# A relational graph layer on one core: a small first source transfer, one raw chunk and one late chunk on SyncE, the weights on ScalarE's queue

## The chip, the cores and the metric

One core of a Trainium2 chip. The metric is the device time of one launch in microseconds (us); the kernel before takes 3051.82 us (median of three runs, 3049.64 to 3067.2). Engines are named as in the profile: PE (TensorE matmul) and PEld (its weight load), DVE (VectorE), ACT (ScalarE), POOL (GpSimd), SP (SyncE). An engine's name with a q behind it is its sequencer, which issues DMAs and waits.

## What is computed

There are 12500 nodes with 256 features and 212500 edges sorted by destination, each with one of 8 types. Every node's row is normalized over its features and passed through a ReLU; every edge fetches the row of its source node, multiplied by the matrix of its type, and the results are summed by destination; a loop matrix, a bias and the input are added.

```python
def reference(x, src, dst, edge_type_8, weight, h_bias, loop_weight):
    h = jnp.maximum(_layernorm(x, axis=-1), 0.0)
    hx = jnp.einsum('ni,rio->rno', h, weight)
    msg = hx[edge_type_8, src]
    agg = jax.ops.segment_sum(msg, dst, num_segments=12500)
    return x + agg * 0.5 ** 0.5 + h_bias + (h @ loop_weight) * 0.5 ** 0.5
```

## The kernel before, in words

**Stages.** First a table of the normalized rows is written to DRAM: 13 groups of rows (`LN_GROUPS + 1`, eight rows to each of 128 partitions, the last one smaller). SP loads a group of x into one of three buffers (line 324, and from the fourth on only once the group three before it has been scaled, line 323), DVE takes statistics (line 628) and scales, ACT scales and rounds (lines 492, 498) and stores to the table (line 478). Then the main loop runs over 1661 chunks of 128 edges, in 98 steps of K = 17 chunks (12 in the last), one step for each tile of 128 destination nodes. For a chunk the rows of its 128 sources must lie in SBUF; PE multiplies them by a one-hot matrix (line 1032), DVE adds the result into a ring of node sums (line 831) and makes the one-hot of the chunk 17 further on (line 757). Between chunks PE multiplies finished tiles by the weights (line 964), and DVE and ACT write them out. After the last chunk come the products of the last tile (line 957), which wait until every chunk is added, then one DVE instruction (line 804) and the last store.

**Who fetches a chunk's rows.** There are four kinds of chunk.
- The last chunk of each of the first 96 steps is a raw one (`is_raw`): POOL gathers its rows of x, not of the table, by one indirect DMA each (line 415), while the table is still being made. They are normalized in place later.
- 36 chunks are SP's (`sync_chunks`, three in every eight steps). `fetch_rows` of SP loads 32 row offsets into registers (line 347) and issues 32 DMAs of one row, 1 KB each (line 352), four times over. It has three buffers: chunk j waits until PE has used chunk j - 3 (line 344).
- 23 chunks are ACT's (`scalar_chunks`), fetched in the same way (line 545), 32 rows in a tile's turn.
- The other 1506 are POOL's, from the table, one indirect DMA each (line 426), in 15 buffers; before every fourth one POOL waits until PE has used the buffers that it is about to fill (line 424).

PE takes the chunks strictly in order, so a chunk that has not landed holds everything behind it.

**Order of the queues around the change.** SP's program is: sources in two parts (512 columns, line 319, and the rest after the second load of x, line 326), the loads of x, the lists of destinations and types between them, a wait for the whole table (line 334), the five weight and bias transfers (lines 336 to 339), the flag that picks the main path (line 373), a wait for the offsets list (`list_ready`), then its 36 chunks and a last wait for the stores (line 379). POOL waits for the first sources, gathers the 96 raw chunks, waits for the table and begins with the table's chunks. ACT, after the table, clears the ring (line 578), fetches the first two own tiles and the first tile of x, and scales the first raw group (`scale_raw(0)`). PE waits for the weights at step 2 and DVE at step 3. The offsets of SP's and ACT's chunks are made once: DVE splits the listed sources (lines 877 to 884), PE transposes them, DVE scales them (line 890).

The chunk numbered 1659 (`E_CHUNKS - 2`) is the one before the last; POOL fetches it in the kernel before. The second branch of each engine (`Else`) serves other edge lists and does not run here.

Of the kernel before, what the change touches and what calls it, by code (L numbers as in the profile page):

```python
# [4 lines left out]
def relational_graph_layer(nc, x, src, dst, etype, weight, h_bias, loop_weight, out, edge_chunks):  # L5
# [3 lines left out]
    i32 = mybir.dt.int32  # L9
    ALU = mybir.AluOpType  # L10
# [3 lines left out]
    P = 128  # L14
    N, D = x.shape
    R = weight.shape[0]
    C = dst.shape[1]
    E_CHUNKS = edge_chunks
    TILES = -(-N // P)
    STEPS = TILES  # L20
    K = C // STEPS
    K_LAST = E_CHUNKS - (STEPS - 1) * K
    H = D // P
# [22 lines left out]

    RAW_GROUPS = 12
    RAW = RAW_GROUPS * G
    FIRST_SOURCES = 512

    SYNC_K = K // 2
    SYNC_STEPS = [range(3, STEPS - 1, 8), range(6, STEPS - 1, 8), range(8, STEPS - 1, 8)]
# [23 lines left out]

    table = nc.dram_tensor("h_table", (N, 2 * D), fp16, kind="Internal").ap()

    table_bytes = table.rearrange("n d -> (n d)").bitcast(mybir.dt.uint8).rearrange("(a b) -> a b", a=1)

    sync_steps = sorted(s for steps in SYNC_STEPS for s in steps)
    sync_chunks = [K * s + SYNC_K for s in sync_steps]
    list_ranges = [(K * steps[0] + SYNC_K, K * steps.step, len(steps)) for steps in SYNC_STEPS]
    scalar_chunks = [K * s + SCALAR_K for s in SCALAR_STEPS]
    list_ranges.append((K * SCALAR_STEPS[0] + SCALAR_K, K * SCALAR_STEPS.step, len(SCALAR_STEPS)))
    listed = [a + d * i for a, d, n in list_ranges for i in range(n)]
    LISTED = len(listed)

    ctx = ExitStack()
    with ctx:  # L90
        def sb(name, shape, dt):
            return ctx.enter_context(nc.sbuf_tensor(name, shape, dt))
# [4 lines left out]
        def sem(name):  # L97
            return ctx.enter_context(nc.semaphore(name))
# [19 lines left out]
        ident = sb("ident", [P, P], fp16)  # L118
        index_now = sb("index_now", [P, 1], i32)
        rows = sb("rows", [P, NB + SB + AB, 2 * D], fp16)  # L120
        list_low = sb("list_low", [P, LISTED], i32)
        list_parts = sb("list_parts", [P, 2, LISTED], fp16)
        row_offsets = sb("row_offsets", [LISTED, P], i32)
# [62 lines left out]
        s_split = sem("split_ready")  # L186
        s_tab = [sem(f"table_stored{i}") for i in range(2)]
        s_nodes = sem("edges_nodes_loaded")
        s_src = [sem(f"edges_sources_loaded{i}") for i in range(2)]
        s_steps = sem("edges_steps_loaded")  # L190
        s_raw = [sem(f"raw_rows_landed{g}") for g in range(RAW_GROUPS)]
        raw_onehot_ready = sem("raw_onehot_ready")
        s_key_room = sem("general_room_free")
        s_types = sem("edges_types_loaded")
# [89 lines left out]
        def chunks_before(s):  # L284
            return min(K * s, E_CHUNKS)

        def raw_step(s):
            if s == 0:
                return 0
            g = (s + 4) // G  # L290
            return g if (s + 4) % G == 0 and 0 < g < RAW_GROUPS else None
# [24 lines left out]
        @block.sync  # L316
        def _(sp):

            sp.dma_start(src_i[:, 0:FIRST_SOURCES], src[:, 0:FIRST_SOURCES]).then_inc(s_src[0], 16)
            for i in range(LN_GROUPS + 1):  # L320
                n, g = group_rows(i)
                if i >= XB:
                    sp.wait_ge(s_norm, i - XB + 1)
                sp.dma_start(xg[0:n, i % XB, 0:g, :], x_group(i)).then_inc(s_x[i % XB], 16)
                if i == 1:
                    sp.dma_start(src_i[:, FIRST_SOURCES:], src[:, FIRST_SOURCES:]).then_inc(s_src[1], 16)
                if i == XB - 1:
                    sp.dma_start(dst_i, dst).then_inc(s_nodes, 16)
                    sp.dma_start(base_i[:, :], dst[0:1, :].broadcast_to([P, C])).then_inc(s_nodes, 16)
                    sp.dma_start(step_base[:, :], dst[0, :].rearrange("(s k) -> s k", k=K)).then_inc(s_steps, 16)  # L330
                if i == 5:
                    sp.dma_start(type_i, etype).then_inc(s_types, 16)
            for b in range(2):
                sp.wait_ge(s_tab[b], TAB_DONE[b])
            for h in range(H):
                sp.dma_start(w_sb[:, h, 0:R, :], weight[:, h * P:(h + 1) * P, :].rearrange("r p o -> p r o")
                             ).then_inc(s_w, 16)
                sp.dma_start(w_sb[:, h, R, :], loop_weight[h * P:(h + 1) * P, :]).then_inc(s_w, 16)
            sp.dma_start(bias_b[:, :], h_bias.broadcast_to([P, D])).then_inc(s_w, 16)

            def fetch_rows(j):
                b = j % SB
# [31 lines left out]
            with sp.If(unfit < 1):  # L374
# [3 lines left out]
                for b in range(2):  # L378
                    sp.wait_ge(stored[b], 16 * ((TILES + 1 - b) // 2))
            with sp.Else():  # L380
                sp.wait_ge(s_zeros, 2)
                for i in range(ZERO_DMAS):
                    a, b = i * ZERO_ROWS, min(SUM_ROWS, (i + 1) * ZERO_ROWS)
                    sp.dma_start(sums_table[a:b, :].rearrange("(p j) d -> p (j d)", p=P),
                                 zeros_row[:, 0:(b - a) // P * D]).then_inc(g_zeroed, 16)
                sp.wait_ge(g_added, 16 * E_CHUNKS)
                general_tile(0, P)
                general_x_tile(0, P)
                with sp.Fori(0, TILES - 2) as t:
                    general_tile(t + 1, P)  # L390
                    general_store(t, P)
                    general_x_tile(t + 1, P)
                general_tile(TILES - 1, LAST)
                general_store(TILES - 2, P)
                general_x_tile(TILES - 1, LAST)
                general_store(TILES - 1, LAST)
                sp.wait_ge(stored[0], 16 * TILES)

        @block.gpsimd
        def _(pool):  # L400
# [6 lines left out]
            nc.gpsimd.affine_select(out=ident[:, :], in_=ident[:, :], compare_op=ALU.not_equal, fill=1.0,  # L407
                                    base=0, pattern=[[-1, P]], channel_multiplier=1).then_inc(s_const, 1)

            pool.wait_ge(s_src[0], 16)  # L410
            for r in range(RAW):
                c = K * r + K - 1
                if c >= FIRST_SOURCES and c - K < FIRST_SOURCES:
                    pool.wait_ge(s_src[1], 16)
                nc.gpsimd.indirect_dma_start(  # L415
                    out=raw[:, r, :], out_offset=None, in_=x[:, :],
                    in_offset=bass.IndirectOffsetOnAxis(ap=src_i[:, c:c + 1], axis=0),
                ).then_inc(s_raw[r // G], 16)
# [18 lines left out]
            with pool.Else():  # L437
                pool.wait_ge(g_prep, 1)
                for g in range(RAW_GROUPS):
                    pool.wait_ge(s_raw[g], 16 * G)  # L440
                nc.gpsimd.memset(ident32, 0.0).then_inc(s_const, 1)
                nc.gpsimd.memset(before, 1.0).then_inc(s_const, 1)
                nc.gpsimd.iota(spill, [[0, 1]], base=SPILL, channel_multiplier=1,
# [22 lines left out]
        def _(act):  # L466
# [36 lines left out]
            def scale_raw(g):  # L503
                i = LN_GROUPS + 1 + g
                deviation(i)
                act.wait_ge(s_scale, i + 1)
                act.wait_ge(s_raw[g], 16 * G)
                for j in range(G):
                    last = nc.scalar.activation(raw[:, G * g + j, :], raw[:, G * g + j, :], ACT.Relu,  # L509
                                                bias=shift[:, i % 2, j:j + 1], scale=rstd[:, i % 2, j:j + 1])  # L510
                last.then_inc(s_norm, 1)

            def clear_tile(t):
                act.wait_ge(out_ready, t + 1)
                nc.scalar.copy(ring[:, :, ring_slot(t):ring_slot(t) + P],  # L515
                               zeros[:, :].unsqueeze(1).broadcast_to([P, HR, P])).then_inc(cleared, 1)

            def own_tile(t):
                n = P if t < TILES - 1 else LAST
# [53 lines left out]
            with act.If(unfit < 1):  # L573
# [6 lines left out]
                for t in range(2):  # L580
                    own_tile(t)
                own_x_tile(0)
                scale_raw(0)
                act.wait_ge(list_ready, 1)
                for t in range(TILES - 2):
# [17 lines left out]
            with act.Else():  # L603
                for b in range(2):
                    act.wait_ge(s_tab[b], TAB_DONE[b])
                nc.scalar.copy(stage[:, :, :], zeros[:, :].unsqueeze(1).broadcast_to([P, HR, P])).then_inc(s_zeros, 1)
                act.wait_ge(s_src[0], 16)
                act.wait_ge(s_src[1], 16)
                general_chunk(0)
                with act.Fori(1, E_CHUNKS) as c:  # L610
                    general_chunk(c)
                general_stage(0)
                with act.Fori(1, TILES) as t:
                    general_stage(t)

        @block.vector
        def _(dve):
# [113 lines left out]

            def first_zeros():
                nc.vector.memset(zeros[:, :], 0.0).then_inc(s_zeros, 1)

            pieces = {
                0: first_zeros, 1: places, 2: steps_ahead, 3: lambda: place_range(0, ALU.max),
# [23 lines left out]
            def raw_statistics(g, k):  # L760
                i = LN_GROUPS + 1 + g
                if 1 <= k <= G:
                    if k == 1:
                        dve.wait_ge(s_raw[g], 16 * G)
                        dve.wait_ge(s_var, i)
                    last = row_statistics(k - 1, raw[:, G * g + k - 1, :])
                    if k == G:
                        link(last)
                        variances(i)
                if k == G + 1:  # L770
                    scales(i)
# [98 lines left out]
                dve.sem_inc(g_target, 1)  # L870

            def split_sources():
                dve.wait_ge(s_src[0], 16)
                dve.wait_ge(s_src[1], 16)
                first = 0
                for a, d, n in list_ranges:
                    nc.vector.tensor_scalar(list_low[:, first:first + n], src_i[:, a:a + d * (n - 1) + 1:d],
# [250 lines left out]
```

## Time and profile before

| | us |
|---|---|
| median of three runs | 3051.82 |
| the three runs | 3067.2, 3051.82, 3049.64 |
| profiled execution | 3030.25 |
| its span, first to last instruction | 3028.5 |
| busy in the span: PE / PEld / DVE / POOL / ACT | 1716.7 / 1295.3 / 1301.7 / 1518.2 / 344.8 |

The profiled execution is one launch with the hardware profiler on; all durations below come from it, on a clock that starts with its span. Busy time counts instructions that an engine executes; what a sequencer issues or waits for is not in it, so SP has no busy time at all although it issues 4608 row transfers. The mean granted clock of PE is 0.777 of full speed. The table is made in the first 205 us; the rest is the main loop.

### The profile page before, as it was taken

To read this page: it belongs to the slowest core of one execution; us is meant where nothing else is said; L and a number is where in the kernel's file an instruction comes from. 1 tells how busy PE (TensorE), PEld (TensorE's weight loads), DVE (VectorE), ACT (ScalarE), POOL (GpSimd) and SP (SyncE) were. 2 spreads that over 40 slices of the span, in tenths; PEclk is the share of its full clock that TensorE was granted. 3 is DMA by queue.
4 is the path that set the end of the run, shared out by engine and by line. 5 is a ranking of instruction groups with operands and counts; after the bars stand their busy time and mean duration, and the time that the engine had idled before them with its cause. 6 is when DMAs were issued, how large, how long until landed. Compare 5 with 4: busy or idle time off the path is not lost.

```text
span 3028.5 us, 45671 instructions
## 1 busy us (share of the span) xinstructions
PE 1716.7 (57%) x10568; PEld 1295.3 (43%) x10568; DVE 1301.7 (43%) x4144; ACT 344.8 (11%) x427; POOL 1518.2 (50%) x1610
## 2 busy tenths in 40 slices
PE   0005746756656656665665565665664665665666
PEld 0003534535444544444444453443553543444555
DVE  3354533534443543443433453543543543443443
ACT  2350100100100100100100100100100100010000
POOL 7426545545444554554554454554554544554552
PEclk9998777777877777777786787776777777777778
DMA  7453322333232332332332232332332332332332
GB/s 253 155 209 91 104 77 84 99 86 90 83 89 81 95 92 76 93 95 70 89 94 80 83 102 77 91 95 75 95 94 70 99 89 78 89 97 72 99 96 57
DMA packets 141489, 290.71 MB, mean 96 GB/s; under 512 B 38542, under 2 KB 86026, under 8 KB 138142
## 3 DMA queue, kind: packets, MB, share of 16 engines
q0 software_dynamic: 76896, 210.08, 24.3%
q10 hardware_dynamic: 49922, 54.25, 5.5%
q1 hardware_dynamic: 14396, 23.45, 2.5%
q8 instruction: 84, 1.38, 0.2%
q14 instruction: 191, 1.56, 0.2%
HBM read 262.02 MB, written 25.60 MB: 95 GB/s over the span
## 4 chain that ended last, share of the span: by engine, by line
SPq 56%; issue 34%; PE 3%; DVE 2%; DMA 2%; another core or an unknown queue 2%; ACT 1%; DVEq 0%; ACTq 0%
SPq L352 48%; SPq L347 7%; PE psum L964 2%; PE psum L1032 1%; DMA room<-x 1%; DMA rows<-h_table 1%; DVE stats L628 1%; ACT psum L492 1%; DMA h_table<-room 0%; DVE room L831 0%; PE psum L957 0%; DVE mv L635 0%; DVE root L660 0%; DVE rstd L662 0%
## 5 line engine op out<-in xcount | busy, mean ns | idle before, releaser
L426 POOL DMA_INDIRECT rows<-h_table,src_i x1506 | 1425.4, 946 | 1451.5 <-PE psum L1032 786.6
L831 DVE TENSOR_TENSOR room<-room,psum 128x256 f32 x1661 | 694.8, 418 | 1528.3 <-PE psum L1032 858.5
L964 PE MATMUL psum<-w_sb,room 128*128 128x256 f32 x3104 | 1157.6, 496 | 164.2 <-issue 99.1
L1032 PE MATMUL psum<-onehot,rows 128*128 128x128 f16 x6260 | 720.1, 244 | 924.2 <-DMA rows<-h_table 450.7
L1032 PEld LDWEIGHTS psum<-onehot,rows 128*128 128x128 f16 x6260 | 521.4, 110 | 1233.2 <-DMA rows<-h_table 465.8
L964 PEld LDWEIGHTS psum<-w_sb,room 128*128 128x128 f32 x3104 | 676.3, 247 | 263.5 <-issue 140.9
L757 DVE TENSOR_SCALAR onehot<-lane,base_i 128x128 f16<-128x128 f16 x1565 | 432.8, 277 | 67.3 <-DVE room L831 2.5
L515 ACT COPY room<-zeros 128x2048 f32<-128x2048 f32 x94 | 178.5, 1899 | 2283.2 <-DVE result L785 1109.2
L969 PE MATMUL psum<-w_sb,own_hT 128*128 128x256 f32 x384 | 122.0, 399 | 2.9 <-issue 2.8
L1073 PE MATMUL psum<-unfit_p,ones 128*1 128x6 f32 x2 | 0.2, 170 | 195.2 <-DVE room L670 195.2
L415 POOL DMA_INDIRECT raw<-x,src_i x96 | 91.8, 957 | 31.1 <-issue 28.9
L1073 PEld LDWEIGHTS psum<-unfit_p,ones 128*1 128x1 f32 x2 | 0.1, 80 | 195.1 <-issue 195.1
L1014 PE MATMUL psum<-raw_onehot,raw 128*128 128x128 f32 x384 | 65.8, 287 | 17.8 <-issue 14.0
L1014 PEld LDWEIGHTS psum<-raw_onehot,raw 128*128 128x128 f32 x384 | 60.9, 195 | 27.5 <-issue 18.7
L969 PEld LDWEIGHTS psum<-w_sb,own_hT 128*128 128x128 f32 x384 | 59.5, 194 | 4.7 <-issue 4.3
L492 ACT ACTIVATE psum<-room,shift,rstd 128x256 f32<-128x256 f32 (+1 forms) x98 | 49.1, 553 | 34.7 <-remote 17.6
L509 ACT ACTIVATE raw<-raw,shift,rstd 128x256 f32<-128x256 f32 x96 | 48.5, 587 | 16.0 <-issue 9.2
L550 ACT COPY own_hT<-psum 128x256 f32<-128x256 f32 x96 | 35.2, 367 | 96.9 <-remote 71.3
L935 PE MATMUL psum<-ident,own 128*128 128x128 f16 x392 | 45.4, 249 | 0.0
L785 DVE TENSOR_TENSOR result<-result,bias_b 128x256 f32<-128x256 f32 x97 | 41.8, 431 | 3.3
L782 DVE SCALAR_TENSOR_TENSOR result<-psum,own_x 128x256 f32<-128x256 f32 x97 | 40.5, 418 | 0.0
L628 DVE BATCH_NORM_STATS2 stats<-raw 128x6 f32<-128x256 f32 x96 | 40.3, 420 | 0.0
(64 smaller groups left out, 252.6 us busy)
## 6 DMA issues: line engine op xcount, KB each, us to landing
rows<-h_table SPq DMA_DIRECT2D x4608, 1.0 KB
rows<-h_table ACTq DMA_DIRECT2D x2944, 1.0 KB
rows<-h_table,src_i POOLq DMA_INDIRECT x1506
own<-h_table ACTq DMA_DIRECT2D x97, 128.0 KB
own_x<-x ACTq DMA_DIRECT2D x97, 128.0 KB
out<-result ACTq DMA_DIRECT2D x97, 128.0 KB
room<-x SPq DMA_DIRECT2D x12, 1024.0 KB
h_table<-room ACTq DMA_DIRECT2D x12, 1024.0 KB
```

The source lines that it names most:

```text
L347: _, start = nc.values_load_multi_w_load_instructions(row_offsets[q:q + 1, p:p + SYNC_LOAD], engines=[mybir.EngineType.SP], min_val=0, max ...
L352: sp.dma_start(rows[p + i:p + i + 1, NB + b, :].bitcast(mybir.dt.uint8), table_bytes[:, bass.ds(start[i], ROW_BYTES)]).then_inc(sync_lande ...
L415: nc.gpsimd.indirect_dma_start(out=raw[:, r, :], out_offset=None, in_=x[:, :], in_offset=bass.IndirectOffsetOnAxis(ap=src_i[:, c:c + 1], a ...
L426: nc.gpsimd.indirect_dma_start(out=rows[:, q % NB, :], out_offset=None, in_=table[:, :], in_offset=bass.IndirectOffsetOnAxis(ap=src_i[:, c ...
L492: last = nc.scalar.activation(hp[0:n, b, j, :], xg[0:n, i % XB, j, :], ACT.Relu, bias=shift[0:n, b, j:j + 1], scale=rstd[0:n, b, j:j + 1])
L515: nc.scalar.copy(ring[:, :, ring_slot(t):ring_slot(t) + P], zeros[:, :].unsqueeze(1).broadcast_to([P, HR, P])).then_inc(cleared, 1)
L757: nc.vector.tensor_scalar(onehot[:, c % K, :], lane[:, :], slot[:, c:c + 1], None, ALU.is_equal).then_inc(onehot_ready, 1)
L831: nc.vector.tensor_tensor(window, window, sum_of(c).rearrange("p (a w) -> p a w", w=W), ALU.add).then_inc(added, 1)
L964: nc.tensor.matmul(ps_out[:, 0:D], nodes[:, m, :], w_sb[:, h, r, :], start=(m == 0), stop=False)
L969: last = nc.tensor.matmul(ps_out[:, 0:D], own_nodes[:, h, :], w_sb[:, h, R, :], start=False, stop=(h == H - 1))
L1014: last = nc.tensor.matmul(sum_of(c)[:, h * P:(h + 1) * P], raw[:, s, h * P:(h + 1) * P], raw_onehot[:, :], start=True, stop=True)
L1032: last = nc.tensor.matmul(sum_of(c)[:, h * P:(h + 1) * P], now[:, part * D + h * P:part * D + (h + 1) * P], onehot[:, k, :], start=(part = ...
```

## The change

Four edits. The sources come in three parts, of 64 columns, 448 columns and the rest, the first two ahead of the loads of x. The last raw chunk (number 95 of the 96, `LATE_RAW`) leaves POOL: SP loads its 128 sources into one partition, DVE multiplies them by the row size, and SP fetches the 128 rows of x one by one, 16 behind each of the loads of x number 5 to 12. The five weight and bias transfers move from SP, after the table, to ACT, after the first own tiles. Chunk 1659 moves from POOL to SP, as its 37th, behind the other 36.

```diff
-    FIRST_SOURCES = 512
+    SOURCE_PARTS = [0, 64, 512, C]
+    LATE_RAW = RAW - 1
+    LATE_RAW_CHUNK = K * LATE_RAW + K - 1
+    LATE_ROWS = 16
...
-    sync_chunks = [K * s + SYNC_K for s in sync_steps]
+    sync_chunks = [K * s + SYNC_K for s in sync_steps] + [E_CHUNKS - 2]
...
+    list_ranges.append((E_CHUNKS - 2, 1, 1))
...
         def _(sp):
-            sp.dma_start(src_i[:, 0:FIRST_SOURCES], src[:, 0:FIRST_SOURCES]).then_inc(s_src[0], 16)
+            def source_part(i):
+                a, b = SOURCE_PARTS[i:i + 2]
+                sp.dma_start(src_i[:, a:b], src[:, a:b]).then_inc(s_src[i], 16)
+
+            def late_raw_rows(p):
+                _, start = nc.values_load_multi_w_load_instructions(
+                    late_offsets[0:1, p:p + LATE_ROWS], engines=[mybir.EngineType.SP],
+                    min_val=0, max_val=(N - 1) * ROW_BYTES,
+                    skip_runtime_bounds_check_because="the sources of edges are nodes")
+                for i in range(LATE_ROWS):
+                    sp.dma_start(raw[p + i:p + i + 1, LATE_RAW, :].bitcast(mybir.dt.uint8),
+                                 x_bytes[:, bass.ds(start[i], ROW_BYTES)]).then_inc(s_late_raw, 16)
...
+            source_part(0)
+            source_part(1)
             for i in range(LN_GROUPS + 1):
                 n, g = group_rows(i)
                 if i >= XB:
                     sp.wait_ge(s_norm, i - XB + 1)
                 sp.dma_start(xg[0:n, i % XB, 0:g, :], x_group(i)).then_inc(s_x[i % XB], 16)
                 if i == 1:
-                    sp.dma_start(src_i[:, FIRST_SOURCES:], src[:, FIRST_SOURCES:]).then_inc(s_src[1], 16)
+                    source_part(2)
+                    with nc.allow_non_contiguous_dma(reason="one chunk of sources, 128 words"):
+                        sp.dma_start(late_src[:, :], src[:, LATE_RAW_CHUNK:LATE_RAW_CHUNK + 1].rearrange("p a -> a p")
+                                     ).then_inc(s_late, 16)
...
                 if i == 5:
                     sp.dma_start(type_i, etype).then_inc(s_types, 16)
+                    sp.wait_ge(late_ready, 1)
+                if 5 <= i < 5 + P // LATE_ROWS:
+                    late_raw_rows((i - 5) * LATE_ROWS)
             for b in range(2):
                 sp.wait_ge(s_tab[b], TAB_DONE[b])
-            for h in range(H):
-                sp.dma_start(w_sb[:, h, 0:R, :], weight[:, h * P:(h + 1) * P, :].rearrange("r p o -> p r o")
-                             ).then_inc(s_w, 16)
-                sp.dma_start(w_sb[:, h, R, :], loop_weight[h * P:(h + 1) * P, :]).then_inc(s_w, 16)
-            sp.dma_start(bias_b[:, :], h_bias.broadcast_to([P, D])).then_inc(s_w, 16)
...
         def _(pool):
-            pool.wait_ge(s_src[0], 16)
             for r in range(RAW):
+                if r == LATE_RAW:
+                    continue
                 c = K * r + K - 1
-                if c >= FIRST_SOURCES and c - K < FIRST_SOURCES:
-                    pool.wait_ge(s_src[1], 16)
+                for i, first in enumerate(SOURCE_PARTS[:-1]):
+                    if c >= first and c - K < first:
+                        pool.wait_ge(s_src[i], 16)
...
         def _(act):
+            def weights():
+                for h in range(H):
+                    act.dma_start(w_sb[:, h, 0:R, :], weight[:, h * P:(h + 1) * P, :].rearrange("r p o -> p r o")
+                                  ).then_inc(s_w, 16)
+                    act.dma_start(w_sb[:, h, R, :], loop_weight[h * P:(h + 1) * P, :]).then_inc(s_w, 16)
+                act.dma_start(bias_b[:, :], h_bias.broadcast_to([P, D])).then_inc(s_w, 16)
...
                 own_x_tile(0)
+                weights()
                 scale_raw(0)
...
         def _(dve):
             def first_zeros():
                 nc.vector.memset(zeros[:, :], 0.0).then_inc(s_zeros, 1)
+                dve.wait_ge(s_late, 16)
+                nc.vector.tensor_scalar(late_offsets[:, :], late_src[:, :], float(ROW_BYTES), None, ALU.mult
+                                        ).then_inc(late_ready, 1)
```

The waits of ACT and DVE on the last raw group are split to match (seven gathers and SP's 128 rows).

## Rows read from the trace of the kernel before

**Rows 1.** The page: the chain that ended last, shares of the span by engine.

```profile
SPq 56%; issue 34%; PE 3%; DVE 2%; DMA 2%; another core or an unknown queue 2%; ACT 1%; DVEq 0%; ACTq 0%
```

**Rows 2.** SP's rows and loads: count, ns min/median/max, first and last start.

```profile
L352 SPq DMA_DIRECT2D rows<-h_table x4608: 2/219/1517, 211.5 to 2984.6; - x192
L347 SPq TENSOR_LOAD <-row_offsets x144: 259/2118/2318, 209.5 to 2972.4; - x144
```

**Rows 3.** Who waited for whom: us in total, times, longest.

```profile
SPq L347 <- PE psum L1032: 37.9, 21, 2.2
...
PE psum L1032 <- DMA rows<-h_table: 450.7, 34, 27.6
...
POOL rows L426 <- PE psum L1032: 786.6, 165, 28.9
...
SPq L379 <- DMA out<-result: 42.9, 1, 42.9
```

**Rows 4.** SP's row transfers, two stretches, columns as in rows 2.

```profile
L352 SPq DMA_DIRECT2D rows<-h_table x11: 3/697/726, 215.0 to 230.6; - x11
...
L352 SPq DMA_DIRECT2D rows<-h_table x32: 31/220/497, 2974.8 to 2984.6; - x32
```

**Rows 5.** POOL's gathers from 211 to 2985 us, columns as in rows 2.

```profile
L426 POOL DMA_INDIRECT rows<-h_table,src_i x1495: 940/946/1107, 211.1 to 2974.7; - x187
```

**Rows 6.** The chain that ended last, 2965 to 3029 us: start, us, what.

```profile
2972.42 2.32 SPq L347
...
2984.60 1.21 DMA rows<-h_table
...
2989.12 1.81 PE psum L964 x4
...
3014.94 0.92 PE psum L964 x4
3015.86 0.86 PE psum L950 x4
...
3017.86 6.95 PE psum L957 x32
```

**Rows 7.** POOL's last gathers in order of time: start, us, idle before.

```profile
2993.03 0.94 POOL L426 DMA_INDIRECT rows<-h_table,src_i  x1 [17.43 <-PE psum L1032]
...
3000.53 0.95 POOL L426 DMA_INDIRECT rows<-h_table,src_i  x1 [0.30 <-issue]
```

**Rows 8.** PE by stretches at the end: us, busy, granted clock, DMA share, GB/s.

```profile
2985.80:2992.50 6.70, 6.65 (x31) 0.56 0.13 35
2993.00:3000.00 7.00, 6.81 (x63) 1.00 0.30 86
```

**Rows 9.** SP's first and last weight transfer, ACT's next instruction.

```profile
204.56 0.38 SPq L336 DMA_DIRECT2D w_sb<-weight  x1
...
207.94 0.61 SPq L339 DMA_DIRECT2D bias_b<-h_bias  x1
...
237.48 0.30 ACT L472 ACTIVATE std<-mv,eps 128x8 f32<-128x8 f32 x1 [24.10 <-issue]
```

**Rows 10.** POOL's raw gathers: the first in order of time, and all of them.

```profile
3.83 1.10 POOL L415 DMA_INDIRECT raw<-x,src_i  x1 [2.19 <-DMA src_i<-src]
...
L415 POOL DMA_INDIRECT raw<-x,src_i x96: 942/946/1876, 3.8 to 123.7; - x96
```

**Rows 11.** Rounds of the table stage: DVE's statistics, loads in the chain.

```profile
82.28 2.37 DVE L628 BATCH_NORM_STATS2 stats<-room 128x6 f32<-128x256 f32 x7
...
115.94 2.37 DVE L628 BATCH_NORM_STATS2 stats<-room 128x6 f32<-128x256 f32 x7
...
143.01 7.28 DMA room<-x
...
174.59 10.11 DMA room<-x
```

**Rows 12.** DVE's statistics of the third group, in order of time.

```profile
14.51 2.71 DVE L628 BATCH_NORM_STATS2 stats<-room 128x6 f32<-128x256 f32 x8
```

More of the change, by code:

```diff
@@ L77, in relational_graph_layer @@
     table = nc.dram_tensor("h_table", (N, 2 * D), fp16, kind="Internal").ap()
+    x_bytes = x.rearrange("n d -> (n d)").bitcast(mybir.dt.uint8).rearrange("(a b) -> a b", a=1)
     table_bytes = table.rearrange("n d -> (n d)").bitcast(mybir.dt.uint8).rearrange("(a b) -> a b", a=1)
     sync_steps = sorted(s for steps in SYNC_STEPS for s in steps)
-    sync_chunks = [K * s + SYNC_K for s in sync_steps]
+    sync_chunks = [K * s + SYNC_K for s in sync_steps] + [E_CHUNKS - 2]
     list_ranges = [(K * steps[0] + SYNC_K, K * steps.step, len(steps)) for steps in SYNC_STEPS]
@@ L120, in relational_graph_layer @@
         rows = sb("rows", [P, NB + SB + AB, 2 * D], fp16)
+        late_src = sb("late_src", [1, P], i32)
+        late_offsets = sb("late_offsets", [1, P], i32)
         list_low = sb("list_low", [P, LISTED], i32)
@@ L188, in relational_graph_layer @@
         s_nodes = sem("edges_nodes_loaded")
-        s_src = [sem(f"edges_sources_loaded{i}") for i in range(2)]
+        s_src = [sem(f"edges_sources_loaded{i}") for i in range(len(SOURCE_PARTS) - 1)]
         s_steps = sem("edges_steps_loaded")
         s_raw = [sem(f"raw_rows_landed{g}") for g in range(RAW_GROUPS)]
+        s_late = sem("late_sources_loaded")
+        late_ready = sem("late_offsets_ready")
+        s_late_raw = sem("late_raw_rows_landed")
         raw_onehot_ready = sem("raw_onehot_ready")
@@ L285, in chunks_before, with raws_gathered @@
             return min(K * s, E_CHUNKS)
+        def raws_gathered(g):
+            return G - 1 if g == LATE_RAW // G else G
         def raw_step(s):
@@ L317, in _ @@
         def _(sp):
-            sp.dma_start(src_i[:, 0:FIRST_SOURCES], src[:, 0:FIRST_SOURCES]).then_inc(s_src[0], 16)
+            def source_part(i):
[11 more added lines that the diff above has]
+                for h in range(H):
+                    sp.dma_start(w_sb[:, h, 0:R, :], weight[:, h * P:(h + 1) * P, :].rearrange("r p o -> p r o")
+                                 ).then_inc(s_w, 16)
+                    sp.dma_start(w_sb[:, h, R, :], loop_weight[h * P:(h + 1) * P, :]).then_inc(s_w, 16)
+                sp.dma_start(bias_b[:, :], h_bias.broadcast_to([P, D])).then_inc(s_w, 16)
+            source_part(0)
+            source_part(1)
             for i in range(LN_GROUPS + 1):
@@ L439, in _ @@
                 for g in range(RAW_GROUPS):
-                    pool.wait_ge(s_raw[g], 16 * G)
+                    pool.wait_ge(s_raw[g], 16 * raws_gathered(g))
+                pool.wait_ge(s_late_raw, 16 * P)
                 nc.gpsimd.memset(ident32, 0.0).then_inc(s_const, 1)
@@ L506, in scale_raw @@
                 act.wait_ge(s_scale, i + 1)
-                act.wait_ge(s_raw[g], 16 * G)
+                act.wait_ge(s_raw[g], 16 * raws_gathered(g))
+                if g == LATE_RAW // G:
+                    act.wait_ge(s_late_raw, 16 * P)
                 for j in range(G):
@@ L516, in clear_tile, with weights @@
                                zeros[:, :].unsqueeze(1).broadcast_to([P, HR, P])).then_inc(cleared, 1)
+            def weights():
+                for h in range(H):
+                    act.dma_start(w_sb[:, h, 0:R, :], weight[:, h * P:(h + 1) * P, :].rearrange("r p o -> p r o")
+                                  ).then_inc(s_w, 16)
+                    act.dma_start(w_sb[:, h, R, :], loop_weight[h * P:(h + 1) * P, :]).then_inc(s_w, 16)
+                act.dma_start(bias_b[:, :], h_bias.broadcast_to([P, D])).then_inc(s_w, 16)
             def own_tile(t):
@@ L582, in _ @@
                 own_x_tile(0)
+                weights()
                 scale_raw(0)
@@ L606, in _ @@
                 nc.scalar.copy(stage[:, :, :], zeros[:, :].unsqueeze(1).broadcast_to([P, HR, P])).then_inc(s_zeros, 1)
-                act.wait_ge(s_src[0], 16)
-                act.wait_ge(s_src[1], 16)
+                for part in s_src:
+                    act.wait_ge(part, 16)
                 general_chunk(0)
@@ L763, in raw_statistics @@
                     if k == 1:
-                        dve.wait_ge(s_raw[g], 16 * G)
+                        dve.wait_ge(s_raw[g], 16 * raws_gathered(g))
+                        if g == LATE_RAW // G:
+                            dve.wait_ge(s_late_raw, 16 * P)
                         dve.wait_ge(s_var, i)
@@ L872, in split_sources @@
             def split_sources():
-                dve.wait_ge(s_src[0], 16)
-                dve.wait_ge(s_src[1], 16)
+                for part in s_src:
+                    dve.wait_ge(part, 16)
                 first = 0
```

## The prediction

> **What bounds the kernel now.** I read the chain of waits first, then the instructions of the lines that it names, then who waited for whom, then the last 60 us. The chain lies to more than half on SP's sequencer [rows 1], an engine whose busy time is nil. Its lines show why: SP loads its first offsets at 209.5 us and issues its last row at 2984.6, with 4608 rows and 144 loads between [rows 2], and what waits are put down to its loads come to 37.9 us at most, none over 2.2 us, about the length of a load itself [rows 3]. SP never rests; it is the bound of the main loop. PE on the other side stood 450.7 us, 34 times, for exactly those rows, while POOL stood 786.6 us for PE [rows 3]: POOL has room, SP has none.
>
> What a row costs SP depends on POOL. While POOL hardly gathers, 32 rows start in 9.8 us, 0.315 us each; while it gathers back to back, 11 rows take 15.6 us, 1.56 us each [rows 4]. Over the loop: 2775.1 us, less 4608 x 0.315 = 1451.5 for rows, less 144 x 2.1 = 302.4 for loads, leaves 1021 us, spread over 1495 gathers [rows 2, 5]: a gather takes 0.68 us from SP. So a chunk given to SP costs it about 49 us and a chunk taken from POOL gives it 0.7 us back.
>
> The end: SP issues its last row at 2984.60, it lands after 1.21 us, PE runs the remaining 20 chunks and the last products, and the span ends 42.7 us later, at 3028.5 [rows 6]. SP waits 42.9 us with nothing to do [rows 3]. The question is whether a 37th chunk fits into that.
>
> **The 37th chunk.** A quarter of a chunk, a load and 32 rows, ran from 2972.42 to 2984.82 (2984.60 and one issue of 0.22), 12.4 us [rows 2, 6]. Four make 49.6 us. POOL's last gathers come in this time; in the kernel before there are seven, 1.25 us apart, from 2993.03 to 3000.53 [rows 7], and one of them is the chunk that moves: 6 x 0.68 = 4.1 us. Together 53.7 us from where SP ends now. Chunk 1659 is then due when PE reaches it at 3014.7, its four matmuls being 0.22 us ahead of the row at 3014.94 [rows 6], 30 us after SP's present end. It is over 20 us late, and PE, in order, stands in front of it. No buffer holds SP back: it needs the one of chunk 33, used long before. The landing adds 1.0 us after the last issue's end (1.21 less 0.22).
>
> Behind the chunk nothing is saved. From its matmuls to the end of the span the kernel before takes 3028.5 - 3014.7 = 13.8 us: 3.1 us of matmuls, 6.95 us of last products, then DVE and the store [rows 6]. But PE will have stood for some 20 us, and after SP's last stall it ran at a granted clock of 0.56, near the lower of its levels (1.2 of 2.4 GHz), for 6.7 us before it had 1.00 [rows 8]; four matmuls of line 964 took 1.81 us then against 0.92 later [rows 6]. The 3.1 us become 6.2, so 16.9 us. Bounds: 13.8, if the clock holds, and 23.9, if the last products run slow too. The gather that POOL loses gives nothing: POOL ended at 3001.5 [rows 7], 13 us ahead of PE.
>
> The Trainium skill (DMA: Bandwidth & Descriptors, section Issuing engines are not separate DMA queues) says that starting transfers from several engines saves only the sequencer's time to start them, which is usually small beside the transfer. Here it is the other way round: 49.6 us of issuing against 1.21 us of landing [rows 6]. By the page's "usually small" the 37th chunk would cost about its landing, hidden ahead of 3014.7, and the sum would be the gains below alone, 3048 us.
>
> **The weights.** SP's five issues, 204.56 to 208.55 [rows 9], go, so SP's first load comes 4.0 us earlier. What that is worth at the end depends on how many rows it makes: POOL starts to gather then, so at least 4.0/1.56 = 2.6 rows, which save 0.8 us where SP is free to run, and at most the whole 4.0. I take 2.5. On ACT they stand behind the own tiles and ahead of `scale_raw(0)`, whose first instruction comes at 237.48 after 24.1 us of idleness [rows 9]; that hides five issues (4.0 us on SP). Without that cover PE would get its first raw chunk 4.0 us later. PE's wait for them at step 2 is long after. The 37th entry of the offsets list (two more small DVE instructions) is hidden as well: SP can't use the list before the table is stored at 204.6.
>
> **The small first transfer.** POOL's first gather stood 2.19 us for its sources and started at 3.83 [rows 10]. A smaller transfer saves between nothing and those 2.2 us; I take 0.6, since the landing of one row, 1.21 us, is not free either [rows 6]. The first load of x comes one issue (about 0.4 us) later, hidden while POOL's gathers set the pace.
>
> **The raw chunk.** POOL's 96 raw gathers run back to back from 3.8 to 123.7 us, 1.26 us each [rows 10], and while they do the table stage crawls: statistics of one round start at 82.28, of the next at 115.94, 33.7 us apart; later loads of x come 7.9 us apart (143.01 to 174.59, four rounds) [rows 11]. One gather less ends that 1.25 us sooner; bounds are nothing and a whole slow round less a fast one, 25.8 us, which is a rival. SP's price: a load and 16 rows, 2.1 + 16 x 0.315 = 7.1 us, and 0.4 for the load of x in front, as for the first weights [rows 9]. Three batches fall into slow rounds of 33.7 us, where SP idles; four more stand in front of loads of x in fast rounds, 7.5 against 7.9 us. They just fit. An overrun would go straight through, as the landing of x, 7.28 us of a round, lies in the chain [rows 11]; I charge 0.5 us for all four (bounds 0 and 2). DVE's new wait for the late sources stands ahead of the third group's statistics, which began at 14.51 [rows 12] on a load that SP issues later than those sources; I count nothing, and a late landing would delay the whole table by itself. SP's wait at load 5 has that multiply 30 us behind it.
>
> **The sum.** Table stage 0.5 - 0.6 - 1.25 = -1.35, weights -2.5, together -3.9 us. SP then ends its 36th chunk at 2984.8 - 3.9 = 2980.9; plus 53.7, plus 1.0, plus 16.9 is 3052.5, against 3028.5: +24.0 us. The profiled execution took 3030.25 us, so 3054.3; the median of the runs stands 21.6 us over it, and the same change on the median gives 3075.8, say **3076 us**. With all bounds at their good end (gains 3.45 + 4.0, no price for gathers, 13.8 behind) it is +13, 3065; at the bad end (loss of 2 in the table, gain of 0.8, gathers leaving 5 rows in 7.5 us instead of 24, 6 us, and 23.9 behind) +38, 3090.
>
> **Rivals.** (a) The chunk at the end is hidden: 3048. It needs 128 rows in some 33 us with loads, under 0.2 us a row; against it stand all rows of SP, for it only the 42.9 us of idleness. 0.05. (b) One slow round of the table falls away, because the gathers' end moves to the other side of a step that waits: 25.8 us less, 3050. For it speaks how coarse the rounds are, against it that 1.85 us is little of 33.7. 0.09. Both together, or some gain in the loop that I don't see, would be faster by over 1%: 0.04. (c) Slower: rows issued while 1 MB of x is on its way cost 0.70 us, the median issue under POOL's gathers [rows 4], not 0.315. Then a batch takes 2.1 + 11.2 + 0.4 = 13.7 us, 5.8 over a fast round, at four loads of x: +23 us, 3099. It decides from 0.34 us a row upward. Against it: nothing slowed rows but gathers in the stretches I read, and those are over by then. 0.12. (d) That the small transfer brings POOL no earlier changes 0.6 us. The forecast has 0.65, and 0.05 is left for something slower that I don't see.
>
> About 1% (30 us: below 3021 or above 3082) is what a measurement here can tell from no change. The forecast lies at 0.8%; a fifth of its 0.65, its bad end, is over 3082, with (c) and the rest 0.29 slower. Faster 0.04, same 0.67. The range for 8 in 10 is 3049 to 3096: it leaves out (a), some of (b), the faster cases and the upper part of (c).
>
> **What would show it.** In the changed profile: SP's line 347 and 352 issue without rest to about 3035, 4736 rows in all; PE idles some 20 us in front of chunk 1659, put down to SP's rows, and the last products (32 matmuls) end 7 to 9 us after; POOL's last gather is at about 2997; SP's first load is at 205 or earlier; raw gathers end near 122; x loads in the fast rounds stay 8 us apart. The prediction falls if SP's last row is issued before 3015, if the 36th chunk ends more than 10 us away from 2981, or if fast rounds grow.

## The result

The changed kernel takes 3088.44 us (median of eleven runs, 3074.97 to 3105.52), the kernel before 3058.11 us in as many (3036.36 to 3068.36): a ratio of 1.0104, 95% interval 1.0072 to 1.0135. It is slower by 30 us; forecast were 24, and the range, 3049 to 3096, holds the result. The kernel is slower than before, clear of noise. By the prediction's own bound of 1% it is "slower" (0.29) rather than "same" (0.67), but only just: the middle lies at 1.04%, the interval on both sides of 1%.

The profiled execution took 3086.86 us, with a span of 3085.0 us. That is 56.5 us over the span before, nearly twice what the runs differ by; most of the rest is that the profiled execution before was a quick one, 27.9 us under the median of that kernel's eleven runs, while this one is 1.6 us under the median of its own. Where its lines answer to those of before:

The page, the chain that ended last, shares by engine [rows 1]:

```profile
SPq 59%; issue 36%; DMA 2%; another core or an unknown queue 2%; DVE 1%; PE 1%; ACT 0%; DVEq 0%; ACTq 0%
```

SP's rows and loads (count, ns min/median/max, first and last start) [rows 2]; the last line is the loads from 3014 us on alone:

```profile
L388 SPq DMA_DIRECT2D rows<-h_table x4736: 1/224/1449, 213.7 to 3067.4; - x198
...
L383 SPq TENSOR_LOAD <-row_offsets x148: 631/2128/2690, 211.7 to 3055.2; - x148
...
L383 SPq TENSOR_LOAD <-row_offsets x4: 1462/2206/2217, 3014.2 to 3055.2; - x4
```

Who waited for whom (us, times, longest) [rows 3]:

```profile
SPq L415 <- DMA out<-result: 16.6, 1, 16.6
...
PE psum L1087 <- DMA rows<-h_table: 505.2, 36, 28.7
```

The chain that ended last, from SP's last row on (start, us, what) [rows 6]:

```profile
3067.43 1.21 DMA rows<-h_table
3068.68 0.61 PE psum L1087 x4
3069.29 1.81 PE psum L1019 x4
...
3074.58 6.92 PE psum L1012 x32
3081.62 0.42 DVE result L859
```

PE at the end in order of time, with the idle time before and what ended it:

```profile
3044.21 1.08 PE L1019 MATMUL psum<-w_sb,room 128*128 128x256 f32 x4
3068.68 0.61 PE L1087 MATMUL psum<-onehot,rows 128*128 128x128 f16 x4 [23.39 <-DMA rows<-h_table]
```

And PE by stretches: us, busy (instructions), granted clock, DMA share, GB/s [rows 8]:

```profile
3068.60:3075.00 6.40, 6.32 (x23) 0.58 0.01 3
3075.00:3082.00 7.00, 6.49 (x31) 1.00 0.07 21
```

The reader is to see one thing. SP begins its 37th chunk at 3014.2, the moment the last row of its 36th is issued, and issues its last row at 3067.43; PE has been idle since about 3045.3 and stands 23.39 us in front of chunk 1659. What was SP's idle end, 42.9 us of waiting for the stores, has become 16.6 us, and the span ends 17.3 us after the end of SP's last issue instead of 43.7.

### The profile page after: what moved, and what is told of

Its sections match the earlier page's. It is cut to its first block, busy times and chain, and to the rows that moved or that the text cites. A ratio compares the mean times of both kernels' runs of the same rounds, so it can differ in the third digit from the quotient of the medians.

```text
span 3085.0 us, 46198 instructions
## 1 busy us (share of the span) xinstructions
PE 1709.8 (55%) x10568; PEld 1292.3 (42%) x10568; DVE 1301.3 (42%) x4147; ACT 345.1 (11%) x427; POOL 1522.6 (49%) x1608
## 4 chain that ended last, share of the span: by engine, by line
SPq 59%; issue 36%; DMA 2%; another core or an unknown queue 2%; DVE 1%; PE 1%; ACT 0%; DVEq 0%; ACTq 0%
SPq L388 49%; SPq L383 8%; DMA rows<-h_table 1%; SPq L343 1%; DMA room<-x 0%; PE psum L1087 0%; DVE stats L678 0%; DMA h_table<-room 0%; SPq L338 0%; ACT psum L532 0%; PE psum L1012 0%; DVE rstd L712 0%; DVE root L710 0%; DVE mv L685 0%
## 5 line engine op out<-in xcount | busy, mean ns | idle before, releaser
L840 DVE TENSOR_TENSOR result<-result,bias_b 128x256 f32<-128x256 f32 x97 | 41.3, 426 | 3.3
```

## The experiments

Times are compared within one comparison only, as a ratio to the kernel before, since the kernel before itself took 2993 to 3003 us in these. A number of us behind a ratio is worked out from the ratio, unless medians are named. Where a kernel has one run, its time says nothing of a few us, and its trace is read instead.

**Taking the 37th chunk away, and making it alone.** The first is the changed kernel without it, the second the kernel before with it.

```diff
# no37: the changed kernel, chunk 1659 back on POOL
-    sync_chunks = [K * s + SYNC_K for s in sync_steps] + [E_CHUNKS - 2]
+    sync_chunks = [K * s + SYNC_K for s in sync_steps]
-    list_ranges.append((E_CHUNKS - 2, 1, 1))
# only37: the kernel before, with these two lines the other way round
```

> The changed kernel with chunk 1659 given back to POOL; the other three edits stay. Theory A (SP never rests, and the 37th chunk hangs over the end): behind SP's 36th chunk the changed kernel takes 53.5 us for the 37th, 1.2 us landing and 16.3 us to the end, 71 us, where the kernel before takes 43.7 us, so this kernel is 27 us faster than the changed one and stands within 8 us of the kernel before. Rival B (the other edits cost as much, through the table stage, which ended 6 us later, and through SP's row, which takes 0.318 us instead of 0.314): it stays 10 to 25 us slower than the kernel before, at most 15 us faster than the changed one.

> The kernel before with chunk 1659 moved from POOL to SP as the 37th, and nothing else. Theory A: +27 us, 0.9% slower than the kernel before, SP's last row issued 53 to 54 us after its 36th chunk, PE idle for some 25 us in front of chunk 1659. Rival B: +5 to +15 us, since the larger part of the change's loss comes from its other edits. Rival C (the chunk is hidden at the end): 0 us.

Without the chunk the changed kernel stands at 1.0025 (0.9995 to 1.0056) of the kernel before, 7 us and not clear of zero; the chunk alone costs 1.0083 (1.0053 to 1.0113), 25 us. The two make up the whole change (1.0104), and of 30 us the 37th chunk is some 25. It is the second kernel that decides for theory A: 16 to 34 us leaves out rival B's 5 to 15 and rival C's 0. The first alone, with -2 to 17 us for the other edits, would have left room for rival B. The trace of the chunk alone shows the same end as the changed kernel's (SP's rows of that chunk, then PE in order of time):

```profile
L353 SPq DMA_DIRECT2D rows<-h_table x128: 3/220/667, 2967.3 to 3017.9; - x128
...
3019.16 0.61 PE L1033 MATMUL psum<-onehot,rows 128*128 128x128 f16 x4 [24.11 <-DMA rows<-h_table]
```

**The kernel before, profiled again.**

> The kernel before once more, for a second profile. Theory A: the first one (3028.5 us of span) was a quick draw, so this one's span is nearer 3045 to 3060 us, with SP's row at 0.314 us when it is alone and the table stage ending between 200 and 212 us; the extra time lies in the main loop. Rival D (the loop of the changed kernel is slower by itself, 27 us over 36 chunks): span within 8 us of 3028.

Its span is 2980.6 us, not the 3045 to 3060 that theory A put here, and not within 8 us of 3028 as rival D had it: this comparison ran quicker altogether (median 2996.91 for the kernel before), so that the number settles nothing. What can be read is how far SP's 36 chunks vary, from the first load to the last row: 2775.1 us in the first profile [rows 2], 2737 in this one, and 2745 to 2763 in the five further kernels with 36 chunks and no 37th (no37, and late_raw, first64, weights_act and x_first below), in no order that follows their edits. What makes the difference from run to run was not found. A single profile is good for an end or a stage, not for 1% of the loop.

**Fewer chunks for SP.** This is the test of the bound itself.

```diff
-    SYNC_STEPS = [range(3, STEPS - 1, 8), range(6, STEPS - 1, 8), range(8, STEPS - 1, 8)]
+    SYNC_STEPS = [range(3, STEPS - 1, 3)]     # sp32
+    SYNC_STEPS = [range(4, STEPS - 1, 4)]     # sp24
+    SYNC_STEPS = [range(5, STEPS - 1, 5)]     # sp19
```

> The kernel before with 32 chunks on SP instead of 36 (one in every third step); POOL gathers the other four. Theory A (SP never rests and sets the loop; a chunk costs it 49 us and a gather 0.7 us): 4 x 48.3 = 193 us less of SP's work, so the loop gets shorter until PE's waits for SP's rows, 450 us in all, are shared out; estimate 80 to 190 us faster, 2900 +- 50 us. Rival E (POOL's gathers are what fills the loop, and SP's waits only take up what POOL leaves): 4 gathers of 1.25 us more, 5 us slower or no change.

> The kernel before with 24 chunks on SP (one in every fourth step). Theory A (SP still sets the loop at 32: 79.9 us a chunk, no rest): another 8 x 48.3 = 386 us less of SP's work; the loop gets shorter until PE or POOL takes over, PE's own time without waits for SP's rows being some 2320 us; estimate 2560 to 2650 us. Rival E (POOL's gathers slow the other engines' steps and fill the loop): 2750 us or more.

> The kernel before with 19 chunks on SP (one in every fifth step). Theory A: at 24 SP was no longer the bound, so the five chunks now cost what POOL's gathers cost: 5 x 1.25 us and what they slow in the others; same as with 24 within 1%, ratio 0.85 to 0.86. Rival J (SP's rows slow the others by themselves): another 5% faster, 0.80 to 0.82.

| chunks on SP | ratio to the kernel before | 95% interval | SP's wait for the stores, us |
|---|---|---|---|
| 32 | 0.934 | 0.9298 to 0.9383 | 42.3 |
| 24 | 0.8507 | 0.8479 to 0.8534 | 215.9 |
| 19 | 0.857 | 0.8499 to 0.8642 | 336.2 |

The four chunks taken from 36 give 189 us by the medians (2996.91 to 2807.59), 47 each, and 198 by the ratio (185 to 210), 46 to 53 each; worked out from the rows were 48.3 each, 193. So SP is the bound at 36, and a chunk costs it about what was worked out. Theory A's 80 to 190 us was reached at its end; the 2900 +- 50 us beside it was missed, in a comparison whose kernel before is 61 us quicker than that of the result. Eight more give 0.083 of the kernel before, some 250 us, 31 each: somewhere on the way SP stops being the bound (2555.34 us lies just under the 2560 to 2650 expected; nothing was run between 24 and 32). PE's waits for SP's rows, 450.7 us in 34 with 36 chunks [rows 3], are 251.1 us in 28 with 32, and with 24 there are none. The chain that ended last, with 32 and then with 24 chunks:

```profile
SPq 53%; issue 35%; PE 5%; DVE 3%; DMA 2%; another core or an unknown queue 2%; ACT 1%; DVEq 0%; ACTq 0%
```

```profile
PE 55%; issue 16%; DVE 15%; another core or an unknown queue 9%; DMA 2%; DVEq 1%; ACT 1%; POOL 0%; POOLq 0%; ACTq 0%
```

With 24, SP's sequencer is gone from the chain, which now lies on PE, and SP has ended long before the span (its rows, and its waits):

```profile
L352 SPq DMA_DIRECT2D rows<-h_table x3072: 2/206/1396, 201.6 to 2336.9; - x192
...
SPq L379 <- DMA out<-result: 215.9, 1, 215.9
...
SPq L347 <- PE psum L1032: 9.3, 10, 1.6
```

The last line is worth a second thought: with 24 chunks, too, SP hardly waits for anything before its last row. Its chunks take 89 us each there (24 in 2135 us), among POOL's gathers. That a sequencer never rests does not make it the bound by itself; that PE waits for its rows does.

Rival E, that POOL's gathers fill the loop of the kernel before, is out: POOL gathers four and twelve chunks more here, and the kernel is quicker by 198 and some 450 us. At 19 nothing more is gained, so SP's rows do not slow the others by themselves (rival J expected 0.80 to 0.82). The kernel with 24 chunks, 2555.34 us against 3002.51, beats the kernel before by 15%.

**The chunk at the end where SP has rest.** 24 chunks, and chunk 1659 as the 25th (the two lines of only37 on sp24).

> 24 chunks on SP and chunk 1659 as its 25th. Theory A (the chunk at the end is dear only where SP has no rest; with 24 chunks SP ended 216 us before the span): the 25th is issued while SP would rest, so nothing changes against 24 chunks: ratio to the kernel before 0.845 to 0.855. Rival I (a chunk of SP's at the end always comes late, because its rows wait for the buffer or for POOL): 0.858 or more.

0.8542 (0.8476 to 0.8609), against 0.8507 (0.8479 to 0.8534) without it: no difference that is clear of noise. The times alone would not settle it, as the interval reaches past rival I's 0.858, and the two intervals together leave room for the 25 us of a full SP. The trace does: SP issues its last row at 2422.3 and waits 138.1 us for the stores behind it, and PE never waits for SP's rows. The chunk that hangs over the end of a full SP is there long before PE wants it when SP has rest.

**The other three edits.** One kernel each: the sources in three parts; the late raw chunk on SP; the weights on ACT.

```diff
# first64: the kernel before, with
-    FIRST_SOURCES = 512
+    SOURCE_PARTS = [0, 64, 512, C]
# late_raw: the changed kernel without its 37th chunk, the weights on SP again, and
+    SOURCE_PARTS = [0, 512, C]
# weights_act: the kernel before, with the five transfers in ACT's program behind own_x_tile(0)
```

> The kernel before with the sources in three parts (64, 448 and the rest) and nothing else. Theory A (the first rounds of the table stage stand on the path before POOL's gathers slow the stage: POOL starts 0.8 us sooner, the first load of x lands 0.5 us later, and one round fewer gets through): the second group is rounded at about 38 us instead of 25 to 28 and the table ends near 211 us, where the kernel before ends it at 196 to 205. Rival F (it is the late sources or SP's rows of x that slow the stage): the table ends at 196 to 205 us. SP's lone row stays at 0.313 us.

> The kernel before with the last raw chunk fetched by SP in 16 rows behind each of eight loads of x, its sources loaded and scaled on their own; first part of the sources 512 columns, weights on SP, 36 chunks. Theory A: the table ends at 196 to 205 us, the batches hidden. Rival F: it ends near 211 us. In either case: if SP's lone row takes 0.318 us in the main loop, this edit is what lengthens it (SP then takes rows of two tensors), and the kernel is 5 to 20 us slower; if it stays at 0.313 us, within 5 us.

> The kernel before with the five weight transfers on ACT and nothing else. SP's first offsets load comes 1.0 us after the table is there instead of 4.9; table end and lone row as in the kernel before (196 to 205 us, 0.313 us). Rival G (the longer row comes with the weights' move): 0.318 us.

first64: theory A fell. ACT starts on the finished table at 203.21 us, not near 211, although the second group is rounded at 33.62, on the way to the changed kernel's 38.06 (the kernel before: 27.61). late_raw: 203.16 us, and 1.0007 (0.9985 to 1.0030) in time; rival F is out as well. weights_act: SP's first offsets load comes at 203.7 us with the table there at 202.8, 0.9 us behind it instead of 4.9, as expected. One expectation came true in a small thing: late_raw issues a row of the table in 224 ns (median) where first64, weights_act and the kernel before [rows 2] take 219, and no37 and the changed kernel take 224 as well. It is 224 in all four kernels whose SP also fetches the late chunk's rows of x (the fourth is x_first below) and 219 in all others with 36 or 37 chunks; that the second tensor is the reason was not tested. Of the 5 to 20 us that were expected with it, 2 are measured, and at most 9 by the interval. (SP's rows of late_raw, of weights_act.)

```profile
L387 SPq DMA_DIRECT2D rows<-h_table x4608: 2/224/1397, 210.0 to 2953.2; - x192
```

```profile
L354 SPq DMA_DIRECT2D rows<-h_table x4608: 2/219/1400, 205.7 to 2966.5; - x192
```

**Why the table is 6 us later when no edit alone makes it so.** The changed kernel issues its third load of x behind the small part, the rest of the sources and the late sources, at 3.87 us. In x_first, which is the changed kernel without its 37th chunk, the last two go behind that load, and the load goes out some 1.2 us sooner.

```diff
-                if i == 1:
+                if i == XB - 1:
                     source_part(2)
...                      # late_src likewise; DVE's multiply moves to places(), one round later
```

> The changed kernel without its 37th chunk, and with the rest of the sources and the late sources issued behind the third load of x instead of ahead of it; DVE's multiply of the late sources goes one round later. Theory A' (neither the small first transfer nor the late chunk alone slowed the table, which ended at 203 us with each; together they put the third load of x 1.2 us later, its statistics start at 16.7 instead of 14.5 us, and one round fewer gets through before the gathers' slow rounds): third group rounded before 50 us, table ends at 195 to 205 us. Rival H (the rows that SP fetches during the slow rounds, or POOL's earlier start, slow the table): it ends near 211 us as in the changed kernel.

The table is ready at 204.88 us, with all of SP's batches and POOL's earlier start still there: rival H is out. The third group is rounded at 52.02, 2 us later than expected and 20 earlier than in the changed kernel. DVE's statistics of the third group, and ACT's rounding of the first six groups and of the twelfth, in the changed kernel:

```profile
16.70 1.41 DVE L678 BATCH_NORM_STATS2 stats<-room 128x6 f32<-128x256 f32 x4 [1.35 <-issue]
...
19.14 1.87 ACT L538 CAST room<-psum 128x2048 f16<-128x2048 f32 x1
...
38.06 1.87 ACT L538 CAST room<-psum 128x2048 f16<-128x2048 f32 x1
...
71.72 1.87 ACT L538 CAST room<-psum 128x2048 f16<-128x2048 f32 x1
...
113.19 1.87 ACT L538 CAST room<-psum 128x2048 f16<-128x2048 f32 x1
...
141.16 1.87 ACT L538 CAST room<-psum 128x2048 f16<-128x2048 f32 x1
...
149.44 1.87 ACT L538 CAST room<-psum 128x2048 f16<-128x2048 f32 x1
...
197.12 1.87 ACT L538 CAST room<-psum 128x2048 f16<-128x2048 f32 x1
```

The same in x_first (the third group's statistics and the second, third and sixth rounding), with the start of ACT's work on the finished table:

```profile
15.18 2.65 DVE L676 BATCH_NORM_STATS2 stats<-room 128x6 f32<-128x256 f32 x8
...
32.38 1.87 ACT L536 CAST room<-psum 128x2048 f16<-128x2048 f32 x1
...
52.02 1.87 ACT L536 CAST room<-psum 128x2048 f16<-128x2048 f32 x1
...
141.88 1.87 ACT L536 CAST room<-psum 128x2048 f16<-128x2048 f32 x1
...
204.88 3.60 ACT L625 COPY room<-zeros 128x4096 f32<-128x4096 f32 x1 [9.18 <-DMA h_table<-room]
```

The sixth rounding in the kernel before:

```profile
143.01 1.86 ACT L498 CAST room<-psum 128x2048 f16<-128x2048 f32 x1
```

And what DVE's third group of statistics waits for in no37, whose edits at the start are those of the changed kernel (in which the profile puts the 1.35 us down to "issue"); these views of DVE end at 18 us, so the group of statistics, 2.71 us in all, is cut there:

```profile
16.59 1.73 DVE L677 BATCH_NORM_STATS2 stats<-room 128x6 f32<-128x256 f32 x5 [0.93 <-DMA room<-x]
```

While POOL gathers, a round soon takes some 28 to 42 us, and after that 8; so what counts is how many rounds get through before the gathers end. When the fast rounds begin, at 140 to 143 us, the changed kernel and no37 have rounded five groups, x_first, first64, late_raw and the kernel before six. The changed kernel's fast rounds begin 1.85 us sooner than those of the kernel before, but it has one more of 8.0 us to go, which makes the 6.2 us at the end. The third group's statistics start at 16.70 and 16.59 us in the two kernels with five, and at 14.46 to 16.08 in the others, so half a microsecond lies between first64, which still gets its six, and no37. The other thing that x_first moves, DVE's multiply of the late sources, is not what held the statistics up: in the changed kernel it starts at 15.14, right behind the instruction before it, and takes 0.21 us. Each of these tables is one profile.

## Why the prediction was right, and where it was not

**The bound.** SP without rest, PE in order in front of its rows, POOL with room: shown, most plainly by the kernels with 32 and 24 chunks. The marginal price of a chunk, 48.3 us, was 46 to 53.

**The 37th chunk.** Predicted 53.7 us from the end of the 36th to the end of SP's last issue: measured 53.5 (3014.2 to 3067.43 and one issue), with the six gathers of POOL that were counted in it. Landing 1.2. Behind it 16.9 us were put, from the matmuls of chunk 1659 to the end: measured 16.3 (3068.68 to 3085.0), at a granted clock of 0.58 until about 3075, near the lower of the two levels (1.2 of 2.4 GHz), behind 23.39 us without work, as after SP's stall before [rows 8]. One of the signs did not fit the prediction's own sum: the last products end 12.8 us after the chunk's matmuls begin, not 7 to 9 (the sum has 6.2 + 6.95, 13.2). The parts make 53.7 + 1.0 + 16.9 - 43.7 = 28 us; alone the chunk cost 25 (16 to 34).

Rival (a), the chunk hidden at the end, is out: 128 issues and four loads follow each other on one sequencer and make 53.5 us, and of the landings only the last, 1.21 us, comes on top. The Trainium skill (DMA: Bandwidth & Descriptors, Issuing engines are not separate DMA queues) says that the time to start a transfer is usually small beside the transfer. For a single row the trace agrees, with 224 ns for an issue against 1.21 us to the landing. The prediction's "the other way round" set the issues of a whole chunk against the landing of one row; what it got right is that the issues add up.

**The weights.** SP's start came 4.0 us closer to the table, as worked out. What that saves at the end (2.5 taken) is too small for these runs to show. ACT, behind the five issues, still stood idle until 244.17, 24.55 us in all (24.1 before), so the cover was there.

**The table stage is the step that failed.** Worked out was a gain of 1.35 us; it ends 6.2 us later (210.80 against 204.56 [rows 9]), and SP's first load comes at 211.7 where the signs had 205 or earlier. The gain's own parts were right: POOL's first gather starts 0.9 us sooner (0.6 taken) and its last 1.82 us sooner (1.85 taken):

```profile
2.93 1.10 POOL L454 DMA_INDIRECT raw<-x,src_i  x1 [1.29 <-DMA src_i<-src]
...
121.86 0.95 POOL L454 DMA_INDIRECT raw<-x,src_i  x1 [0.30 <-issue]
```

But the argument that the loads of x, issued a little later, are "hidden while POOL's gathers set the pace" holds only once the gathers do set it. The statistics of the first three groups still ran at full speed, 2.71 us each, and there the third load is what DVE waits for. Rival (b) had the coarse step, one round more or less, but with the other sign, and its price, 25.8 us, was a slow round less a fast one. The slow rounds end with POOL's gathers, so what was lost is made up in a fast round, 8.0 us.

**SP's batches did not just fit.** In the changed kernel's table stage (SP in order of time; each line of `raw<-x` is a batch of 16 rows):

```profile
76.94 41.31 SPq L343 DMA_DIRECT2D raw<-x  x16
118.94 0.71 SPq L359 DMA_DIRECT2D room<-x  x1
123.14 16.70 SPq L343 DMA_DIRECT2D raw<-x  x16
141.15 0.37 SPq L359 DMA_DIRECT2D room<-x  x1
145.40 5.87 SPq L343 DMA_DIRECT2D raw<-x  x16
151.32 0.87 SPq L359 DMA_DIRECT2D room<-x  x1
```

A batch in a slow round took 41.3 us, 2.6 us a row, more than the 1.56 of rows 4, and held the next load of x back by 5.8 us (due at 113.19, when the fourth group was rounded). In the fast rounds the load went out 1.9 us after it was due (149.44), later ones 1.8 to 2.9. The prediction said that an overrun would go straight through; it did not, the fast rounds kept 8.0 us (141.16 to 197.12, seven), and x_first with the same batches ends its table as the kernel before does. So the mechanism of rival (c) came in small, 0.35 to 0.40 us a row in the fast rounds against the 0.34 that were the limit, and cost the table nothing that can be seen.

**The sum.** Forecast 24 us: 28 for the chunk, -4 for the rest. The runs show 25 for the chunk (interval 16 to 34) and 7 for the rest (-2 to +17); the table's 7.5 us of error goes the way of the rest, though its interval is too wide to prove it. So the total came out near because the chunk's term, by far the largest, was right; for the rest even the sign is likely to have been wrong. The pair of profiles differs by 56.5: SP's first load comes 2.2 us later, its 36 chunks take 27 us longer, the 37th takes 53.5, and the end behind SP is 26.4 us shorter. The 27 us are most likely chance, not the change: no37, with the same other edits, is 7 us slower (17 at most by its interval), not 27; the other profiles of 36 chunks differ by 26 us; and the eleven runs of the kernel before by 32, with its profiled one below them all. The sign that the prediction set for its own fall, SP's 36th chunk more than 10 us away from 2981, came up (3014) without the step being wrong; it asked of one profile what only many runs can tell.

## What to carry to other kernels

Look for the engine whose sequencer never rests, even if its busy time is nil. Then see whether another engine waits for what it delivers, since an engine can go without rest and still not be the bound, as SP with 24 chunks. Work added to the end of a bound engine costs what does not fit into the idle tail behind its last instruction: of 53.5 us, 26.4 went into the tail. Before tuning where its last piece goes, change how much it has: a ninth less gave 6.6% here and a third less 15%, where the edits at the edges moved 1%. A stage that goes in rounds can turn a microsecond at its start into a whole round at its end, so count which transfers stand in front of the first rounds.

## What the runs showed of the hardware

While POOL gathers without pause, SP's row issue goes from 0.315 us to 1.56 [rows 4], and in a slow round of the table stage to 2.6 (16 rows in 41.31 us); how the one slows the other no run shows. In the kernels where SP issues rows of two tensors, the median issue takes 224 ns instead of 219. With 24 chunks on SP, POOL's waits for PE fall from 786.6 [rows 3] to 291.5 us, but the loop still takes some 24 us a step (2553.9 less 195 over 98 steps). PE is busy for 64% of the span and has 55% of the chain that ended last, DVE 15%: what fills the rest was not followed up.
